# Causal mask of the row maxima: from a TensorE product to a VectorE add fused with the diagonal block's maximum

## The edit

TensorE no longer adds the mask to the scores from which maxima are taken. VectorE takes, for each tile, the maximum of the columns ahead of the diagonal block with one instruction, and with a second one it adds the mask to the diagonal block, writes the sum back in place and takes its maximum. The two maxima of the 8 tiles are joined by one more instruction for each head, which waits for the one that joins the persistent keys' maxima. The persistent keys' own maximum moves ahead of the tiles.

```diff
                     for a in range(0, keys, CH):
                         b = min(a + CH, keys)
-                        last = nc.tensor.matmul(s[:, col + a:col + b], qi, kHH[p][h][:, first + a:first + b], start=True, stop=(b < keys))
-                    last = nc.tensor.matmul(s[:, col + keys - P:col + keys], idb[:], maskq[:], start=False, stop=True)
+                        last = nc.tensor.matmul(s[:, col + a:col + b], qi, kHH[p][h][:, first + a:first + b], start=True, stop=True)
...
             def maxima(n, p, h, u):
                 s, use = full()
-                todo = [(m8[h][:, i:i + 1], s[:, col:col + (i + 1) * P + NPM * with_pm]) for i, col, with_pm in USES[u]]
                 if u == 0:
-                    todo.append((pm8[h][:], s[:, PMC:PMC + len(APART) * NPM].rearrange("q (i m) -> q i m", m=NPM)))
-                for dst, src in todo:
-                    last = nc.vector.tensor_reduce(dst, src, AX, ALU.max)
+                    nc.vector.tensor_reduce(pm8[h][:], s[:, PMC:PMC + len(APART) * NPM].rearrange("q (i m) -> q i m", m=NPM), AX, ALU.max)
+                for i, col, with_pm in USES[u]:
+                    diag = col + i * P + NPM * with_pm
+                    nc.vector.tensor_reduce(m8[h][:, i:i + 1], s[:, col:diag], AX, ALU.max)
+                    last = nc.vector.tensor_tensor_reduce(s[:, diag:diag + P], s[:, diag:diag + P], maskq[:], 1.0, NEG, ALU.add,
+                                                          ALU.max, accum_out=dm8[h][:, i:i + 1])
...
                 if u == LAST_USE:
                     dve.wait_ge(sa_free, use + 1)
                     apart = m8[h][:, APART[0]::APART[1] - APART[0]]
-                    nc.vector.tensor_tensor(apart, apart, pm8[h][:], ALU.max).then_inc(m_done, 1)
+                    nc.vector.tensor_tensor(apart, apart, pm8[h][:], ALU.max).then_inc(apart_done, 1)
+                    dve.wait_ge(apart_done, n * 2 + h + 1)
+                    nc.vector.tensor_tensor(m8[h][:], m8[h][:], dm8[h][:], ALU.max).then_inc(m_done, 1)
```

More of the change, by code:

```diff
@@ L863, in attention1 @@
         esum = [[sb(f"exp_sum{h}{c}", [P, CH]) for c in range(2)] for h in range(2)]
-        m8, pm8 = two("max_", [P, NI]), two("pm_max", [P, len(APART)])
+        m8, pm8, dm8 = two("max_", [P, NI]), two("pm_max", [P, len(APART)]), two("diag_max", [P, NI])
         mt = two("max_rows", [NI, P], F32R)
@@ L877, in attention1 @@
         rec_done, oT_done, x_done, heads_added, pm_done = sem("rec_done"), sem("oT_done"), sem("x_done"), sem("heads_added"), sem("pm_done")
-        max_done = sem("max_done")
+        apart_done = sem("apart_done")
         with nc.Block() as prep:
```

## The computation

```python
k = jnp.concatenate([pm, k], axis=2)
v = jnp.concatenate([pm, v], axis=2)
scores = jnp.einsum('bhid,bhjd->bhij', q, k) * scale
causal = j <= i + (kv_len - n)
scores = jnp.where(causal, scores, jnp.finfo(scores.dtype).min)
attn = jax.nn.softmax(scores, axis=-1)
out = jnp.einsum('bhij,bhjd->bhid', attn, v)
```

## The kernel as it stood

| what | before |
|---|---|
| median of 3 runs | 3103.89 us (3100.96 to 3107.32) |
| the profiled execution, time and span | 3098.44 us, 3096.6 us |
| TensorE busy | 2754.1 us (89%) |
| VectorE busy | 2261.9 us (73%) |
| ScalarE busy | 1593.6 us (51%) |
| GpSimd busy | 825.6 us (27%) |

### Its profile

The page is one execution under the profiler, slowest core; times in us unless marked ns, Lnnn a source line. Parts: engine busy times, 40 slices in busy tenths (PEclk is TensorE's granted clock), DMA queues, the critical chain, the costliest instruction groups (busy, mean ns, idle before and its releaser), DMA issues. The chain is left out here.

```text
span 3096.6 us, 49361 instructions
## 1 busy us (share of the span) xinstructions
PE 2754.1 (89%) x15616; PEld 1631.4 (53%) x15616; DVE 2261.9 (73%) x3851; ACT 1593.6 (51%) x2652; POOL 825.6 (27%) x735
## 2 busy tenths in 40 slices
PE   4888888887755799999999999999999987999998
PEld 2111111114533466566565665665665656888888
DVE  6999999996666788888888889888888752322222
ACT  2899999995311344444444444444444434444443
POOL 0000000003321544544544435445445320000000
PEclk7899999999887799999999999999999998999999
DMA  5311111100001000000000000000000001000000
GB/s 160 74 32 31 30 30 30 30 0 2 7 8 40 13 17 19 9 19 19 9 19 19 9 19 13 15 19 9 19 19 9 10 1 62 4 8 4 5 4 8
DMA packets 38906, 66.51 MB, mean 21 GB/s; under 512 B 4973, under 2 KB 23542, under 8 KB 38298
## 3 DMA queue, kind: packets, MB, share of 16 engines
q1 hardware_dynamic: 38810, 65.24, 7.5%
HBM read 37.70 MB, written 10.49 MB: 16 GB/s over the span
## 5 line engine op out<-in xcount | busy, mean ns | idle before, releaser
L357 DVE TENSOR_REDUCE s_neg_max<-s_scores 128x1 f32<-128x1024 f32 x512 | 597.5, 1214 | 35.4 <-PE s_scores L298 28.2
L382 ACT ACTIVATE s_exps<-s_scores,s_neg_max 128x1024 f32<-128x1024 f32 x512 | 569.7, 1115 | 58.2 <-DVE s_neg_max L357 54.3
L1274 DVE TENSOR_TENSOR s_exp_sum<-s_exp_sum,s_exps 128x512 f32<-128x512 f32 (+4 forms) x768 | 523.3, 724 | 19.0 <-PE s_outT L1084 14.8
L1173 ACT ACTIVATE s_exps<-s_scoresT 128x512 f32<-128x512 f32 (+3 forms) x640 | 287.1, 473 | 398.5 <-PE s_scoresT L1064 159.3
L298 PE MATMUL s_scores<-s_q_stack,s_k_stack 96*128 96x512 bf16 x1024 | 314.2, 393 | 86.3 <-ACT s_exps L382 49.8
L1232 DVE TENSOR_REDUCE s_max<-s_scores 128x1 f32<-128x132 f32 (+7 forms) x512 | 369.8, 750 | 25.9 <-PE s_scores L1038 20.2
L1063 PE MATMUL s_scoresT<-s_q,s_kHH 128*128 128x512 f32 (+3 forms) x768 | 339.8, 443 | 6.9 <-DMA s_q<-s_max_rows 1.7
L1520 ACT ACTIVATE s_hT<-s_ps_h,s_b 128x512 f32<-128x512 f32 x288 | 192.9, 691 | 225.1 <-PE s_ps_h L1453 224.3
L312 PE MATMUL s_post_acc<-s_exps,s_v_scaled 128*32 128x512 f32 x2048 | 275.9, 612 | 22.5 <-ACT post L372 21.8
L1607 DVE SCALAR_TENSOR_TENSOR s_acc<-s_ps_o,s_gates,s_acc 128x128 f32<-128x128 f32 x256 | 72.0, 344 | 304.1 <-PE s_ps_o L1466 304.1
L1084 PE MATMUL s_outT<-s_exps,s_v 128*64 128x512 f32 (+3 forms) x1280 | 293.6, 493 | 0.0
(11 more groups left out here) (198 smaller groups left out, 4684.0 us busy)
## 6 DMA issues: line engine op xcount, KB each, us to landing
s_h_batch<-hT SPq DMA_DIRECT2D x32, 512.0 KB, 3.3
s_q_stack<-q_parts SPq DMA_DIRECT2D x48, 192.0 KB
s_k_stack<-k_parts SPq DMA_DIRECT2D x48, 192.0 KB
s_w<-qkv_wT SPq DMA_DIRECT2D x32, 192.0 KB, 2.3
k_parts<-s_qk_parts SPq DMA_DIRECT2D x40, 128.0 KB, 2.4
q_parts<-s_qk_parts SPq DMA_DIRECT2D x24, 128.0 KB, 2.4
s_w<-w1T SPq DMA_DIRECT2D x1, 2304.0 KB, 9.0
s_w<-w2T SPq DMA_DIRECT2D x1, 2304.0 KB
```

The lines of the kernel that those rows point to most:

```text
L357: nc.vector.tensor_reduce(nm[:, u % RING, h:h + 1], ps[n % RING][:], AX, ALU.max, negate=True).then_inc(max_ready, 1)
L382: nc.scalar.activation(e[:, u % RING, h, :], ps[n % RING][:], ACT.Exp, bias=nm[:, u % RING, h:h + 1], accum_out=den[:, u % RING, h:h + 1]) ...
L1173: nc.scalar.activation(out[:, 0:n_q], stp[r][:, 0:n_q], ACT.Exp, scale=SCALE).then_inc(st_free, 1)
L1274: nc.vector.tensor_tensor(esum[h][c][:, to], esum[h][c][:, to], e[h][RANK[m] % EB][:, of], ALU.add).then_inc(add_done, 1)
```

## Timing with the edit

New time over old: 1.0245, so slower.

| | before | after |
|---|---|---|
| median, us | 3103.80 (3100.96 to 3107.32) | 3178.99 (3177.41 to 3184.5) |
| ratio to before | | 1.0245 [1.0227, 1.0263] |
| span of the profiled execution, us | 3096.6 | 3182.7 |
| TensorE busy, instructions | 2754.1 us, 15616 | 2776.5 us, 15104 |
| VectorE busy, instructions | 2261.9 us, 3851 | 2318.1 us, 4939 |

What follows compares the result with a forecast made beforehand. VectorE's in-order queue was taken to set the pace; 2.7 to 4.3 us a turn added, about 1.2 to 2.8 us staying, times 32 gave 40 to 90 us, lower part likelier: 3150 us, range 3110 to 3200.

Steps and rivals of the forecast that it cites:

- the sum: Second attention: VectorE's added 2.7 to 4.3 us a turn, less what is absorbed, leaves about 1.2 to 2.8 us, times 32 turns.
- TensorE's products lie where it waits anyway: Second attention: 16 masking products removed, at most 3.7 us a turn, mostly where TensorE then waits for VectorE.
- 38.6 + 18.5 us in 17 turns: TensorE's waits for a row maximum to free a score buffer, read as about 3.3 us in each turn.
- The price of a tile on VectorE: Splitting adds one instruction a tile, 0.15 to perhaps 0.25 us; with two combinations of 0.16 us, 2.7 to 4.3 us a turn.
- the slack expected behind that projection: The last tile of a turn was said to have slack behind the value projection; no separate size given.
- the forecast 1.2 to 2.8 us: Part of VectorE's added work expected to stay on the path in each turn of the second attention.
- A hold by GpSimd swallows the work just ahead of it: Additions of exponentials held up while GpSimd runs absorb VectorE work added just ahead, perhaps 0.9 us a turn.

## Review

### Why the change costs 75 us, and where the prediction was right and wrong

**The cause.** The main one is an order on VectorE that the change tips. A third of the way into each turn VectorE adds exponentials, two additions of 260 columns, while GpSimd wants to start a subtraction, and where GpSimd is first both additions wait for it. Before, in every second turn VectorE started 0.02 us ahead of GpSimd, and the turn took 45.9 us; in the others it came 0.05 us too late, and the turn took 48.7 us on average. At least 0.2 us more work ahead of the additions loses this race in all turns: the additions hold VectorE for 4.6 to 4.9 us, TensorE idles 2.6 to 3.0 us and then runs for 3.4 or 6.8 us at 1.2 GHz, and all turns take about 50 us. Of the 76 us that 28 turns grew, 60 are in the 14 turns that had won the race. With nothing but 0.15 us of small maxima put ahead of the additions, the old kernel took 3184.5 us, 81 us more; with the additions moved ahead of the race, the changed kernel took 3092.2 us, 87 us less.

The second cause is that VectorE's packed queue got longer. With the additions moved in both kernels, 46 us remain between them, 3045.8 and 3092.2 us, and about 34 us if the masking products are kept beside VectorE's new work (3080.4 us). In the repeated turns it is 1.0 us a turn (45.7 to 46.6 us). The other 12 us lie in the first turns, with a lower clock, and their cause is open.

The two parts do not add up. The old kernel with the 0.15 us took 50.2 us a turn on average, the changed kernel 50.05 us, though its VectorE queue is longer. In most turns of the first VectorE waited 2.0 us for the value projection, in the second 0.65 us, so the further work goes into a wait that is there anyway. The first also kept its masking products, and what their absence gives back in a turn with a lost race was not tested.

**Direction and range: right.** 3150 us with a range of 3110 to 3200 was forecast, and 3179 us measured. But the range was hit partly by luck. The whole forecast of 40 to 90 us came from VectorE's longer queue, and with the race out of the way and the masking products kept that costs about 34 us, less than the lower end; the race and the clock, which the sum does not have, made up for it.

**TensorE's products lie where it waits anyway: right where no race is lost.** It was said that VectorE's in-order queue sets the pace from the middle of a turn, so that the products' 231 ns give little. Three tiles with their products took 0.74 us of TensorE's queue (1623.26 to 1624.00 us before) and take 0.49 us without (1663.26 to 1663.75 us after), 0.08 us for each product and 1.3 us a turn, but taking all of them away where no race is lost moved the time from 3045.8 to 3046.9 us. One reading behind the step was wrong: TensorE's waits for a row maximum were put at 38.6 + 18.5 us in 17 turns, 3.3 us a turn. The 18.5 us ahead of products lie within the 38.6 us ahead of their weight loads, so TensorE itself waited 1.1 us a turn, and those 18.5 us are eight waits of 2.31 us, all in turns that had lost the race.

**The price of a tile on VectorE: too high.** The sum took the lengths of records, 150 ns of fixed cost and up to 0.25 us a tile, 2.7 to 4.3 us a turn. Records of neighbours overlap. Before, a maximum of 132 columns was 0.20 us ahead of the next instruction though 0.29 us long; after, a tile of as many columns (4, then 128 with the mask) goes from 1664.57 to 1664.84 us, 0.27 us. The accumulator read, 142 ns long, shares its start with the next instruction. That is 0.07 to 0.08 us a tile when the queue is packed. The second head's stretch, with its combination, grew by 0.9 us (11.4 to 12.3 us). The change in that head alone cost 15 us, or 0.46 us a turn, as part of it went into VectorE's wait for the value projection; the slack expected behind that projection was real. Where no race is lost, the whole change costs 1.0 us a turn against the forecast 1.2 to 2.8 us.

**A hold by GpSimd swallows the work just ahead of it: true of the hold it was read from, too large, and blind to the other one.** 0.9 us a turn was taken off for it, from a hold of 4.91 us. That is the later pair of additions, of 512 columns. It does swallow what comes ahead: in two odd turns after the change it is 5.2 us long, or 3.9 us where VectorE has waited longer for scores, and it ends 31.5 us into the turn either way. But seven tiles ahead of it, at 0.07 to 0.08 us each, are only about 0.5 us of new work (an estimate from the starts), of which 0.2 us stayed (27.2 to 27.5 us into the turn, with the race out of both kernels). So no more than 0.3 us was swallowed there. The earlier pair, of 260 columns, stood in a race that was won in half of the turns, and there the added work made the hold longer: 3.96 us before and 4.71 us after on average. Only in the turns that had lost the race before did it shrink, from 5.05 to 4.82 us. The forecast did not compare two turns side by side.

**What follows a long hold: missing from the sum.** In the old kernel a first hold that is 2.2 us longer made the turn 1.7 us longer (45.9 to 47.6 us) where TensorE's clock stayed, and 3.2 us longer (49.1 us) where it fell to 1.2 GHz behind TensorE's idle time: the slow products made VectorE late for the later pair of additions too. Neither the idle time nor the clock was considered.

### What to carry to other kernels

Before pricing a change in a loop, compare two neighbouring iterations of the trace. If their lengths differ, look for an order that is decided by hundredths of a microsecond: a small change can lose or win it everywhere. Here 0.15 us of work cost 81 us that way, more than the instructions that were moved. And the same look found a better kernel than either: additions that GpSimd had held, moved to where GpSimd is idle, brought 3103.5 down to 3045.8 us. Price a packed VectorE queue by the distance of starts, not by the lengths of records.

### What the runs showed of the hardware that was not expected

- An idle time of TensorE of the same length does not always lower its clock: in the kernel before, both up to 1159.0 us and up to 1631.4 us TensorE waited 2.31 us for a maximum. Behind the first the granted clock stayed 1.00 and the turn took 47.6 us, behind the second it fell to 0.50 and the turn took 49.1 us. The same split, 4 turns and 10, runs through the 14 odd turns.
- The read of VectorE's accumulator after the fused add and maximum is 142 ns long and cost the queue no time of its own where the next instruction had nothing to wait for (both start at 1664.84 us). Ahead of the combination of the maxima, which waits for it, it shows: 0.17 us from its start to the next (1683.66 to 1683.83 us).
- Where TensorE's slow stretch only makes VectorE's wait for scores longer ahead of a hold by GpSimd, it costs nothing more: turns of the changed kernel with 3.4 and with 6.8 us at 1.2 GHz take the same 49.9 us (50.2 us in the even ones).
- Removing 16 matrix products a turn made no difference with the additions moved ahead in the old kernel (3045.8 and 3046.9 us). In the changed one the kernel without them was 12 us slower (3080.4 and 3092.2 us), 11 us of it in its first four turns. The reason for those first turns stays open.
